# Two graph layers on Trainium2: u rolled by row tiles, weights issued by SyncE, and a new order of the pipeline

## The chip, the cores and the metric

The kernel runs on one core of one Trainium2 chip. Its engines are TensorE (PE), VectorE (DVE), ScalarE (ACT), GpSimd (POOL) and SyncE (SP), which here issues nearly all DMAs. The metric is device time in microseconds. Each engine works through its own queue in order; semaphores join them.

## The reference

For 128 graphs of 128 nodes and 384 features: masked attention with 12 heads, a residual and a layer norm, two layers of graph attention, a residual and a layer norm.

```python
scores = q @ k.T / sqrt(32) + beta * adj;  scores = where(adj > 0, scores, -9e15)
x = layernorm(x + softmax(scores) @ v)                # 12 heads
h = x
for l in range(2):
    u_left  = h @ (h @ W_left[l].T).T / sqrt(384)
    u_right = h @ (h @ W_right[l].T).T / sqrt(384)
    u = u_left * triu(adj, 0) + u_right * triu(adj, 1).T   # adj_tri + diag_mask; swapped adj_tri
    d = exp(u) * adj
    att = d / (sum(d, axis=2) + 1e-10)
    h = relu(layer_norm(att @ (h @ W_lin[l].T + b_lin[l]), ln_a[l], ln_b[l]))
out = layernorm(x + h)
```

## The kernel before

**Tiling.** Two graphs are a group (G = 2), so there are 64 groups. Every tile has 128 partitions. Graph attention works on the transposed u: partition j, free index i. Its 128 rows j fall into four row tiles of 32 (SQ = 32, NQ = 4).

**Two-part products.** Projections are made with values split in a high and a low part, each as three matmuls (L964 to L966, "split product"): q and k (`make_qk`, three blocks of 128 features), v (`make_v`, one for each graph), n (`make_n`, h times the left and right weights, three thirds) and hlin (`make_hlin`, one for each graph).

**Pipeline.** A step of the loop works on seven groups at once. The names in each engine's `body` are the offsets of the group: ahead (+1), now (0), behind (-1), leaving (-2), last (-3), past (-4), gone (-5). Each body is a hand-written list of calls, and its order is the order of the engine's queue. Steps -1 to 6 and the last six are written out, the others are a hardware loop. Where an engine's list begins is a convention: ACT's may begin at another place of PE's step.

**PSUM.** Eight banks hold everything that PE writes. `BANK_TILES` lists for each bank which tiles follow one another; `take` makes PE wait until the tile before is emptied (scores by DVE's `bias_scores`, n and q/k by ACT, u by the gates, context by ACT's `make_z`, the rest by DVE). Scores use four banks at once.

**From u to context.** `make_u` (L1053) multiplies h with n. n holds the right part in 128 columns and then the left part in 128. For row tile a it makes the 160 columns from 32a on, and writes them at the same columns of PSUM. `gate_u` (L822) multiplies them by `gate`, in four operations, one for each row tile, because the columns differ. `gate` comes from POOL (`gates`, L515): adjacency times a triangle `tri` that also holds the factor 1/sqrt(384). `add_u` (L829) adds left and right halves, 256 elements a partition for two graphs. `exp_gates` (L627) takes the exponential of u in place. `weigh` (L834) multiplies by the transposed adjacency and gives att. `context` (L1072) multiplies att with hlin and a column of ones; its last column is the row sum. For layer 0 all this is done in stage leaving, for layer 1 in stages last and past.

**Other chains.** The exponentials of the scores (L601) need the row maxima that `bias_scores` (L744) makes, and the free `row_sum` of the group before, told by the reciprocal in `scale_o` (L768). Probabilities, o, x1 and y are transposed in blocks of 32 by DVE and then moved through DRAM by `park` (four DMAs, L378) and `fetch` (one, L382) on SP. `affine` (L540, L542) is the last layer's scale and offset, on POOL.

**Start.** 27 chunks of weights go to staging tiles, odd ones issued by ACT, even ones by SP; ACT makes the high parts (L575), DVE the low parts (L694). POOL waits for the constants blin, ln0 and ln1 before its first `split_x` (L494), which gives xT_lo for the first q/k product.

Of the kernel before, what the change touches and what calls it, by code (L numbers as in the profile page):

```python
# [11 lines left out]
P = 128  # L12
# [4 lines left out]
G = 2  # L17
# [13 lines left out]

U_COLS = N + SQ
# [12 lines left out]
    [Tile("n", (0, 1), 3), Tile("hlin", (0, 0), 3), Tile("scores", (0,), 0), Tile("scores", (1,), 0)],  # L45
    [Tile("n", (0, 2), 3), Tile("qk", (2,), 0), Tile("scores", (0,), 0), Tile("scores", (1,), 0)],
    [Tile("hlin", (1, 0), 5), Tile("ctx", (1, 1), 5), Tile("scores", (0,), 0), Tile("scores", (1,), 0)],
    [Tile("scores", (0,), 0), Tile("scores", (1,), 0)],
    [Tile("n", (0, 0), 3), Tile("hlin", (1, 1), 5), Tile("n", (1, 0), 4), Tile("ctx", (0, 0), 3), Tile("oT",
     (1,), 1)],  # L50
    [Tile("qk", (0,), 0), Tile("hlin", (0, 1), 3), Tile("n", (1, 2), 4), Tile("u", (1,), 4)],
    [Tile("v", (1,), 1), Tile("ctx", (1, 0), 5), Tile("oT", (0,), 1), Tile("ctx", (0, 1), 3)],
    [Tile("v", (0,), 1), Tile("qk", (1,), 0), Tile("u", (0,), 3), Tile("n", (1, 1), 4)],
# [26 lines left out]
def residual_graph_blocks(nc, xT, x, adj, adjT, w, bqk_cols, bv_rows, beta_col, blin_rows, ln0_cols,  # L80
                          ln1_rows, out):
    ctx = ExitStack()
    with ctx:
# [12 lines left out]
        tri = sb("tri", [P, 2, N])  # L96
# [37 lines left out]
        adj1 = [sb(f"adj1_{l}", [P, 2, G, N]) for l in range(L)]  # L134
        gate = [sb(f"gate{l}", [P, G, 2, N]) for l in range(L)]
# [5 lines left out]
        gated = sb("gated", [P, G, 2, N])  # L141
# [119 lines left out]
        Q_SCALE = float(HD) ** -0.5  # L261

# [55 lines left out]
        def load_weights(engine, c0, c1):  # L318
            for c in range(c0, c1, 2):
                engine.dma_start(stage[c], w[:, c // FB, c % FB, :]).then_inc(stage_loaded[c // FB], 16)  # L320
# [20 lines left out]
        def _(sp):  # L341
# [99 lines left out]
            def more_weights(g, part):  # L441
                if g.first:
                    load_weights(sp, 0, CHUNKS)

            def body(ahead, now, behind, leaving, last, past, gone):
                if ahead: load_xT(ahead)
                if ahead: more_weights(ahead, 0)
                if behind: park_o(behind, 1)
# [705 lines left out]
```

## Time and profile before

| | us |
|---|---|
| median of 3 runs | 2582.53 (2580.93 to 2584.42) |
| the profiled execution | 2574.24 |
| its span, first to last instruction | 2572.5 |
| PE busy (matmul) | 2469.6 |
| DVE busy | 2284.9 |
| ACT busy | 1404.6 |
| POOL busy | 1019.0 |

Busy times are unions of instruction times. Matmuls are pipelined and their recorded times overlap, so what a block of matmuls costs is read from the start of its first to the start of the next block's first. In the chain that ended last PE has 91% of the span.

### The profile page before, as it was taken

How to read it: one execution, taken by the hardware profiler on the slowest of the kernel's cores; microseconds unless marked ns; L12 is line 12 of the kernel's file. 1: busy time of each engine (PE TensorE's matmuls, PEld its weight loads, DVE VectorE, ACT ScalarE, POOL GpSimd, SP SyncE). 2: the span in 40 equal slices, each digit the busy share in tenths (PEclk: the TensorE clock that was granted, in tenths of full speed). 3: DMA queues.
4: the chain of work that ended last, by engine and by line, in shares of the span. 5: the costliest groups of instructions: out<-in, count | busy, mean ns of one | idle time of the engine just before them, and what ended most of it. 6: DMA issues, size and time to landing. Idle time of an engine off the chain costs nothing.

```text
span 2572.5 us, 84893 instructions
## 1 busy us (share of the span) xinstructions
PE 2469.6 (96%) x26624; PEld 2315.1 (90%) x26624; DVE 2284.9 (89%) x7900; ACT 1404.6 (55%) x4764; POOL 1019.0 (40%) x1163
## 2 busy tenths in 40 slices
PE   3799999999999999999999999999999999999996
PEld 3799999999999999999999999999999999999985
DVE  4689999999999999999999999999999999999986
ACT  4455555555555555555555555555555555565542
POOL 0133343443443444434443443444433434434443
PEclk8899999999999999999999999999999999999998
DMA  5676676676676676676676676676676676676662
GB/s 163 205 222 207 207 220 203 201 227 200 205 227 197 204 231 197 201 230 198 204 233 195 204 234 194 204 233 196 203 232 195 203 230 199 202 226 201 201 197 67
DMA packets 373446, 527.25 MB, mean 205 GB/s; under 512 B 107408, under 2 KB 299408, under 8 KB 373392
## 3 DMA queue, kind: packets, MB, share of 16 engines
q1 hardware_dynamic: 370656, 523.01, 66.6%
q10 hardware_dynamic: 2736, 3.55, 0.4%
q8 instruction: 30, 0.49, 0.1%
q14 instruction: 24, 0.20, 0.0%
HBM read 299.90 MB, written 226.49 MB: 205 GB/s over the span
## 4 chain that ended last, share of the span: by engine, by line
PE 91%; DVE 3%; DMA 2%; issue 1%; ACT 1%; POOL 1%; SPq 0%; ACTq 0%; POOLq 0%; DVEq 0%
PE ps L964 24%; PE ps L965 23%; PE ps L966 23%; PE ps L1053 8%; PE ps L1072 7%; PE ps L1014 4%; PE ps L1027 4%; ACT scored L601 1%; DMA probsT<-probs_area 0%; DVE scored L744 0%; DMA ln<-in_ln 0%; SPq L378 0%; DVE scored L755 0%; DVE gated L822 0%; DMA h1T<-y_area 0%
## 5 line engine op out<-in xcount | busy, mean ns | idle before, releaser
L601 ACT ACTIVATE scored<-scored,neg_max 128x128 f32<-128x128 f32 x1536 | 594.9, 390 | 281.5 <-DVE inv_sum L768 279.9
L964 PE MATMUL ps<-hT_hi,w_lo 128*128 128x256 f32 x2304 | 662.6, 288 | 5.4 <-POOL hT_lo L530 5.4
L965 PE MATMUL ps<-hT_lo,w_hi 128*128 128x256 f32 x2304 | 644.5, 280 | 0.0
L966 PE MATMUL ps<-hT_hi,w_hi 128*128 128x256 f32 x2304 | 643.9, 279 | 0.0
L744 DVE CUSTOM_DVE_ANT_0 scored<-ps,bias 128x128 f32<-128x128 f32 x1536 | 351.9, 285 | 110.7 <-PE ps L1014 85.6
L964 PEld LDWEIGHTS ps<-hT_hi,w_lo 128*128 128x128 f32 x2304 | 433.1, 188 | 15.4 <-issue 6.8
L965 PEld LDWEIGHTS ps<-hT_lo,w_hi 128*128 128x128 f32 x2304 | 433.4, 188 | 8.5
L966 PEld LDWEIGHTS ps<-hT_hi,w_hi 128*128 128x128 f32 x2304 | 432.6, 188 | 0.0
L499 POOL TENSOR_TENSOR rstd<-var,half 128x2 f32<-128x2 f32 x128 | 88.4, 690 | 844.0 <-DVE var L900 498.1
L621 ACT ACTIVATE nT<-ps 128x512 f32<-128x512 f32 x384 | 227.3, 593 | 302.1 <-PE ps L966 301.8
L964 PE MATMUL ps<-xT_hi,w_lo 128*128 128x256 f32 x1152 | 342.9, 298 | 31.2 <-POOL xT_lo L494 30.5
L965 PE MATMUL ps<-xT_lo,w_hi 128*128 128x256 f32 x1152 | 325.0, 282 | 0.0
L966 PE MATMUL ps<-xT_hi,w_hi 128*128 128x256 f32 x1152 | 324.1, 281 | 0.0
L601 ACT ACTIVATION_READ_ACCUMULATOR scored<-scored,neg_max 128x1 f32 x1536 | 290.0, 189 | 0.0
L964 PE MATMUL ps<-w_hi,hT_lo 128*128 128x384 f32 x768 | 265.3, 345 | 0.0
L965 PE MATMUL ps<-w_lo,hT_hi 128*128 128x384 f32 x768 | 258.4, 336 | 0.0
L966 PE MATMUL ps<-w_hi,hT_hi 128*128 128x384 f32 x768 | 258.1, 336 | 0.0
L822 DVE TENSOR_TENSOR gated<-ps,gate 32x320 f32<-32x320 f32 x512 | 246.9, 482 | 10.9 <-PE ps L1053 5.8
L964 PEld LDWEIGHTS ps<-xT_hi,w_lo 128*128 128x128 f32 x1152 | 217.7, 189 | 40.1 <-issue 26.1
L627 ACT ACTIVATE u<-u 128x256 f32<-128x256 f32 x128 | 53.6, 419 | 349.8 <-DVE u L829 349.2
L755 DVE STREAM_TRANSPOSE scored<-scored 128x1536 f32<-128x1536 f32 x128 | 227.2, 1775 | 3.3 <-ACT scored L601 3.3
L965 PEld LDWEIGHTS ps<-xT_lo,w_hi 128*128 128x128 f32 x1152 | 217.7, 189 | 8.0
(96 smaller groups left out, 5695.0 us busy)
## 6 DMA issues: line engine op xcount, KB each, us to landing
probs_area<-scored SPq DMA_DIRECT2D x512, 192.0 KB, 3.4
probsT<-probs_area SPq DMA_DIRECT2D x128, 768.0 KB, 4.4
xT_raw<-in_xT SPq DMA_DIRECT2D x64, 384.0 KB, 3.3
adj<-in_adj SPq DMA_DIRECT2D x192, 128.0 KB, 2.2
o_area<-turned SPq DMA_DIRECT2D x512, 48.0 KB, 1.7
o<-o_area SPq DMA_DIRECT2D x128, 192.0 KB, 3.0
x_nat<-in_x SPq DMA_DIRECT2D x64, 384.0 KB, 3.2
x1T_area<-turned SPq DMA_DIRECT2D x256, 96.0 KB, 2.3
```

The lines of the kernel that those rows point to most:

```text
L601: last = nc.scalar.activation(scored[:, b, :, n], scored[:, b, :, n], ACT.Exp, bias=neg_max[:, b, n:n + 1], scale=-1.0, accum_out=row_sum[ ...
L621: nc.scalar.activation(nT[:, p].rearrange("p b s n -> p s b n"), ps[tile][:, :].rearrange("p (s b n) -> p s b n", s=2, b=G), ACT.Identity) ...
L744: last = nc.vector.tensor_tensor_reduce(out=scored[:, b, :, n], in0=ps[tiles[h]][:, blk * N:(blk + 1) * N].rearrange("p (c q) -> p c q", q ...
L755: nc.vector.transpose(squares, squares).then_inc(probs_turned.sem, 1)
L822: last = nc.vector.tensor_tensor(gated[rows].rearrange("p b s n -> p b (s n)")[:, :, cols], u_ps[rows, :, cols], gate[l][rows].rearrange(" ...
L964: nc.tensor.matmul(out_, a_lo, b_hi, start=start, stop=False)
L965: nc.tensor.matmul(out_, a_hi, b_lo, start=False, stop=False)
L966: return nc.tensor.matmul(out_, a_hi, b_hi, start=False, stop=stop)
L1014: last = nc.tensor.matmul(tiles[h][:, blk * N:(blk + 1) * N], qkT[rows, blk, 0, cols], qkT[rows, blk, 1, cols], start=True, stop=True, til ...
L1027: last = nc.tensor.matmul(tile[h * HD:(h + 1) * HD, blk * N:(blk + 1) * N], v[:, b, f:f + HD], probsT[:, b, :, blk * HB + h], start=True, ...
L1053: last = nc.tensor.matmul(tile[a * SQ:(a + 1) * SQ, b * GN + cols.start:b * GN + cols.stop], hT[:, a, b, p], nT[:, p, b].rearrange("p s n ...
L1072: nc.tensor.matmul(tile[:, 0:D + ONES], att[:, b], hlin[:, b], start=True, stop=True) \
```

## The change

It has five parts.

1. **u rolled.** `make_u` writes the 160 columns of every row tile from column 0 of the graph's place on. For row tile a, column c now stands for i = (32a + c) mod 128, and columns 128 to 159 hold the right part of the 32 columns whose left part is in columns 0 to 31. `gate_u` is one operation over all partitions, `add_u` adds only the last 32 columns to the first 32. The exponential reads `rolled` and writes `u` in the plain order: one operation for row tile 0, two for each of the others, each on 32 partitions. It also applies 1/sqrt(384) as its scale.
2. **The gate by DMA.** A third arrangement of the adjacency, `adj_rolled` (160 columns for each j), is prepared with the inputs and loaded straight into `gate`. POOL's `gates` then multiplies only the two blocks of 32 columns in which the diagonal lies. The load of the plain adjacency for the layers is dropped.
3. **New waits.** `gate_u` waits until the other layer's exponential has read `rolled`; `exp_gates` waits until the other layer's `weigh` has read `u`; the load of `gate` waits for `gate_u` instead of `gates`.
4. **Weights.** SP issues all chunks from the seventh on and the constants of the graph layers; ACT issues only three chunks and the attention's constants.
5. **Order.** The lists of all five engines and the banks are new. PE: v is made in the step before (stage ahead, not now), the scores of the second graph one step later (now, not ahead); the second hlin of layer 0 comes before u; layer 0's first hlin stands between the two contexts of layer 1.

```diff
-    [Tile("n", (0, 1), 3), Tile("hlin", (0, 0), 3), Tile("scores", (0,), 0), Tile("scores", (1,), 0)],
...
+    [Tile("scores", (1,), 1), Tile("scores", (0,), 0)],
...
-        gate = [sb(f"gate{l}", [P, G, 2, N]) for l in range(L)]
+        adj1 = [sb(f"adj1_{l}", [P, G, N]) for l in range(L)]
+        gate = [sb(f"gate{l}", [P, G, U_COLS]) for l in range(L)]
...
-                    sp.wait_ge(gate_ready[l].sem, apart(sp, g.value(gate_ready[l], 0)))
-                sp.dma_start(adj1[l][:, 0], adjT[g.index()]).then_inc(adj1_loaded[l].sem, 16)
-                sp.dma_start(adj1[l][:, 1], adj[g.index()]).then_inc(adj1_loaded[l].sem, 16)
+                    sp.wait_ge(u_gated[l].sem, apart(sp, g.value(u_gated[l], 0)))
+                sp.dma_start(adj1[l][:], adjT[g.index()]).then_inc(adj1_loaded[l].sem, 16)
+                sp.dma_start(gate[l][:], adj_rolled[g.index()]).then_inc(adj1_loaded[l].sem, 16)
...
-                    load_weights(sp, 0, CHUNKS)
+                    load_weights(sp, range(0, CHUNKS_QK, 2))
+                    load_weights(sp, range(CHUNKS_QK, CHUNKS))
+                    sp.dma_start(blin[:], blin_rows).then_inc(consts_loaded, 16)
+                    sp.dma_start(ln0[:], ln0_cols).then_inc(consts_loaded, 16)
+                    sp.dma_start(ln1[:], ln1_rows).then_inc(consts_loaded, 16)
...
-                for side in range(2):
-                    last = nc.gpsimd.tensor_tensor(
-                        gate[l][:, :, 1 - side], adj1[l][:, side],
-                        tri[:, side:side + 1, :].broadcast_to([P, G, N]), ALU.mult)
+                own = gate[l][:].rearrange("p b (a q) -> p b a q", q=SQ)[:, :, 0::NQ]
+                nc.gpsimd.tensor_tensor(own, own, tri[:, None].broadcast_to([P, G, 2, SQ]), ALU.mult) \
...
-                nc.scalar.activation(u[:], u[:], ACT.Exp).then_inc(exp_ready[l].sem, 1)
+                wait_layer_before(act, g, l, att_ready, 1)
+
+                for a in range(NQ):
+                    rows = slice(a * SQ, (a + 1) * SQ)
+                    if a:
+                        nc.scalar.activation(u[rows, :, 0:a * SQ], rolled[rows, :, N - a * SQ:N], ACT.Exp, scale=TEMPER)
+                    last = nc.scalar.activation(u[rows, :, a * SQ:N], rolled[rows, :, 0:N - a * SQ], ACT.Exp, scale=TEMPER)
+                last.then_inc(exp_ready[l].sem, 1)
...
-                for a in range(NQ):
-                    rows = slice(a * SQ, (a + 1) * SQ)
-                    cols = slice(a * SQ, a * SQ + U_COLS)
-                    last = nc.vector.tensor_tensor(gated[rows].rearrange("p b s n -> p b (s n)")[:, :, cols],
-                                                   u_ps[rows, :, cols],
-                                                   gate[l][rows].rearrange("p b s n -> p b (s n)")[:, :, cols], ALU.mult)
-                last.then_inc(u_gated[l].sem, 1)
+                wait_layer_before(dve, g, l, exp_ready, 1)
+                nc.vector.tensor_tensor(rolled[:].rearrange("p b n -> p (b n)"), ps[tile][:, 0:G * U_COLS],
+                                        gate[l][:].rearrange("p b n -> p (b n)"), ALU.mult) \
+                    .then_inc(u_gated[l].sem, 1)
...
-                nc.vector.tensor_tensor(u[:], gated[:, :, 0], gated[:, :, 1], ALU.add).then_inc(u_ready[l].sem, 1)
+                nc.vector.tensor_tensor(rolled[:, :, 0:SQ], rolled[:, :, 0:SQ], rolled[:, :, N:U_COLS], ALU.add) \
+                    .then_inc(u_ready[l].sem, 1)
...
-                            last = nc.tensor.matmul(tile[a * SQ:(a + 1) * SQ, b * GN + cols.start:b * GN + cols.stop],
+                            last = nc.tensor.matmul(tile[a * SQ:(a + 1) * SQ, b * U_COLS:(b + 1) * U_COLS],
...
-                if now: make_v(now, 0)
-                if now: make_v(now, 1)
+                if now: scores(now, 1)
...
+                if leaving: make_hlin(leaving, 0, 1)
                 if leaving: make_u(leaving, 0)
                 if now: attend(now, 0)
                 if ahead: scores(ahead, 0)
-                if leaving: make_hlin(leaving, 0, 1)
```

Three places show the order. The first is PE's loop around layer 0's u product (out of n in nT and x1T); L1027 and L1014 are attention's products of the groups now and ahead. Before:

```order
L965 MATMUL ps<-xT_lo,w_hi 128x256
L966 MATMUL ps<-xT_hi,w_hi 128x256
L988 REGISTER_ALU
L1053 MATMUL ps<-nT,x1T 32x160 x24
L1023 ISA
L1027 MATMUL ps<-probsT,v 32x128 x12
L988 REGISTER_ALU
L1014 MATMUL ps<-qkT 128x128 x12
L988 REGISTER_ALU
L964 MATMUL ps<-w_hi,hT_lo 128x384
```

And in the change:

```order
L974 MATMUL ps<-w_lo,hT_hi 128x384
L975 MATMUL ps<-w_hi,hT_hi 128x384
L1062 MATMUL ps<-nT,x1T 32x160 x24
L997 REGISTER_ALU
L1032 ISA
L1036 MATMUL ps<-probsT,v 32x128 x12
L997 REGISTER_ALU
L1023 MATMUL ps<-qkT 128x128 x12
L1048 REGISTER_ALU
L973 MATMUL ps<-hT_hi,w_lo 128x256
```

hlin (384 columns, out of hT) stood behind the scores and now stands ahead of u; behind the scores n follows at once.

The second is DVE's loop at layer 0's gates. Before:

```order
L840 TENSOR_TENSOR hlin<-ps,blin 128x384
L811 STREAM_TRANSPOSE turned<-x 128x4x96 x2
L856 BN_STATS stats<-z 128x6 x2
L859 BN_AGGR mv<-stats 128x2 x2
L816 REGISTER_ALU
L822 TENSOR_TENSOR gated<-ps,gate 32x2x160 x4
L267 REGISTER_ALU x2
```

And in the change:

```order
L868 BN_AGGR mv<-stats 128x2 x2
L849 TENSOR_TENSOR hlin<-ps,blin 128x384
L828 REGISTER_ALU
L831 TENSOR_TENSOR rolled<-ps,gate 128x320
L837 TENSOR_TENSOR rolled<-rolled 128x2x32
L774 STREAM_TRANSPOSE turned<-ps 128x384
L873 TENSOR_SCALAR den<-std 128x2
L876 RECIPROCAL inv<-den 128x2
```

The four gate operations are one; the addition, which stood behind a block of scores and `make_y`, follows it directly, and `make_y` (den, inv) comes after.

The third is ACT's loop at layer 0's exponential. Before:

```order
L634 ACTIVATE z<-ps,inv_att 128x384 x2
L586 REGISTER_ALU
L589 ACTIVATE qkT<-ps,bqk 128x256
L591 ACTIVATE qkT<-ps,bqk 128x256
L626 REGISTER_ALU
L627 ACTIVATE u<-u 128x256
L621 ACTIVATE nT<-ps 128x2x2x128 x2
```

And in the change:

```order
L596 ACTIVATE qkT<-ps,bqk 128x256
L631 REGISTER_ALU
L308 REGISTER_ALU
L638 ACTIVATE u<-rolled 32x256
L637 ACTIVATE u<-rolled 32x2x32
L638 ACTIVATE u<-rolled 32x2x96
L637 ACTIVATE u<-rolled 32x2x64
L638 ACTIVATE u<-rolled 32x2x64
L637 ACTIVATE u<-rolled 32x2x96
L638 ACTIVATE u<-rolled 32x2x32
L626 ACTIVATE nT<-ps 128x2x2x128 x2
```

The exponential keeps its place between the last q/k copy and the copies of layer 1's n, and is seven operations.

## Rows read from the trace of the kernel before

**Rows 1.** Stretches: us, busy (instructions) of PE, PEld, DVE, ACT, POOL, granted clock, DMA
```profile
1000.00:2000.00 1000.00, 991.86 (x10718) 932.94 (x10716) 918.18 (x3191) 563.21 (x1920) 411.52 (x464) 1.00 0.69 210
```

**Rows 2.** Waits of PE: line, what it waited for, us in total, times, longest
```profile
PE ps L964 <- POOL xT_lo L494: 30.5, 3, 25.2
PE ps L1072 <- issue: 22.2, 42, 1.8
```

**Rows 3.** Timeline of PE (start, us, what): first matmuls of layer 0's u
```profile
182.71 0.34 PE L1053 MATMUL ps<-nT,x1T 128*32 128x160 f32 x4
...
1150.86 0.34 PE L1053 MATMUL ps<-nT,x1T 128*32 128x160 f32 x4
...
1189.76 0.34 PE L1053 MATMUL ps<-nT,x1T 128*32 128x160 f32 x4
...
1227.88 0.34 PE L1053 MATMUL ps<-nT,x1T 128*32 128x160 f32 x4
...
2425.75 0.34 PE L1053 MATMUL ps<-nT,x1T 128*32 128x160 f32 x4
```

**Rows 4.** Timeline of DVE, POOL and PE: u to context in a long step, then a short one
```profile
1153.12 0.48 DVE L822 TENSOR_TENSOR gated<-ps,gate 32x320 f32<-32x320 f32 x1
...
1157.13 1.10 POOL L540 TENSOR_TENSOR res<-y,ln 128x384 f32<-128x384 f32 x1 [2.98 <-DVE y L876]
...
1157.27 1.24 DVE L829 TENSOR_TENSOR u<-gated 128x256 f32<-128x256 f32 x1
...
1159.78 0.87 DVE L834 TENSOR_TENSOR att<-u,adj 128x256 f32<-128x256 f32 x1
...
1160.75 0.56 PE L1072 MATMUL ps<-hlin,att 128*128 128x386 f32 x1 [0.51 <-issue]
...
1196.17 0.42 DVE L829 TENSOR_TENSOR u<-gated 128x256 f32<-128x256 f32 x1
...
1197.85 1.00 DVE L834 TENSOR_TENSOR att<-u,adj 128x256 f32<-128x256 f32 x1
...
1198.98 0.53 PE L1072 MATMUL ps<-hlin,att 128*128 128x386 f32 x1
```

**Rows 5.** Timeline of PE in short steps: behind u; hlin, n (three thirds), q/k
```profile
1191.41 0.40 PE L1027 MATMUL ps<-probsT,v 128*32 128x128 f32 x8
...
1209.04 0.34 PE L964 MATMUL ps<-w_hi,hT_lo 128*128 128x384 f32 x1
...
1210.60 0.28 PE L964 MATMUL ps<-hT_hi,w_lo 128*128 128x256 f32 x1
...
1216.96 0.28 PE L964 MATMUL ps<-xT_hi,w_lo 128*128 128x256 f32 x1
```

**Rows 6.** Groups by line and form: count | busy us, mean ns | idle before
```profile
L822 DVE TENSOR_TENSOR gated<-ps,gate 32x320 f32<-32x320 f32 x512 | 246.9, 482 | 10.9 <-PE ps L1053 5.8
L840 DVE TENSOR_TENSOR hlin<-ps,blin 128x384 f32<-128x384 f32 x256 | 142.1, 555 | 5.4 <-PE ps L966 3.2
L829 DVE TENSOR_TENSOR u<-gated 128x256 f32<-128x256 f32 x128 | 89.2, 697 | 0.1
...
L621 ACT ACTIVATE nT<-ps 128x512 f32<-128x512 f32 x384 | 227.3, 593 | 302.1 <-PE ps L966 301.8
L646 ACT ACTIVATE hT_hi<-h1T,ln 128x256 fp32r<-128x256 f32 x192 | 101.1, 595 | 5.9 <-DMA h1T<-y_area 4.8 <-PE ps L966 1.1
L627 ACT ACTIVATE u<-u 128x256 f32<-128x256 f32 x128 | 53.6, 419 | 349.8 <-DVE u L829 349.2
```

**Rows 7.** Timeline of the start: the first xT_lo, a wait of PE, the first u
```profile
23.27 1.80 POOL L494 TENSOR_TENSOR xT_lo<-xT_raw,xT_hi 128x768 fp32r<-128x768 f32 x1 [20.96 <-DMA ln<-in_ln]
...
92.77 0.60 PE L1014 MATMUL ps<-qkT 32*128 32x128 f32 x4 [5.42 <-DVE neg_max L744]
...
114.69 0.34 PE L1053 MATMUL ps<-nT,x1T 128*32 128x160 f32 x4
```

**Rows 8.** Timeline of SP at the end: the last store
```profile
2569.79 0.34 SPq L439 DMA_DIRECT2D out<-res  x1
```

More of the change, by code:

```diff
@@ L657, in body @@
             def body(ahead, now, behind, leaving, last, past, gone):
+                if past: relu_h1(past)
+                if now: copy_qk(now, 1)
+                if now: more_weights(now, 1)
+                if gone: make_z(gone, 1, 0)
+                if gone: make_z(gone, 1, 1)
+                if now: copy_qk(now, 2)
+                if now: more_weights(now, 2)
+                if last: exp_gates(last, 0)
+                if past: copy_n(past, 1, 0)
+                if past: copy_n(past, 1, 1)
+                if leaving: x1T_high(leaving, 0)
+                if last: make_z(last, 0, 0)
+                if last: make_z(last, 0, 1)
                 if leaving: x1T_high(leaving, 1)
@@ L908, in body @@
             def body(ahead, now, behind, leaving, last, past, gone):
-                if now: bias_scores(now, 1, 1)
+                if now: bias_scores(now, 0, 2)
+                if now: copy_v(now, 0)
+                if behind: scale_o(behind, 0)
+                if last: make_y(last, 0)
                 if behind: turn_o(behind, 1)
-                if behind: scale_o(behind, 0)
-                if now: bias_scores(now, 1, 2)
-                if last: make_y(last, 0)
+                if last: turn_y(last, 0)
@@ L914, in body @@
+                if last: turn_y(last, 1)
+                if gone: add_x1(gone, 0)
+                if now: copy_v(now, 1)
+                if now: bias_scores(now, 1, 0)
+                if gone: add_x1(gone, 1)
                 if ahead: split_x(ahead)
                 if ahead: more_weights(ahead, 0)
-                if last: turn_y(last, 0)
-                if last: turn_y(last, 1)
-                if gone: add_x1(gone, 1)
+                if behind: add_x(behind, 0)
                 if gone: norm2(gone)
+                if past: gate_u(past, 1)
@@ L920, in body @@
                 if now: turn_probs(now, 0)
-                if past: gate_u(past, 1)
+                if past: add_u(past, 1)
+                if now: bias_scores(now, 1, 1)
+                if gone: result(gone)
+                if past: copy_hlin(past, 1, 0)
                 if behind: scale_o(behind, 1)
+                if past: weigh(past, 1)
+                if behind: add_x(behind, 1)
+                if behind: norm0(behind)
+                if now: bias_scores(now, 1, 2)
+                if past: copy_hlin(past, 1, 1)
@@ L1123, in every_partition, with rolled_places @@
         return np.broadcast_to(a, (P,) + a.shape)
+    def rolled_places():
+        j, c = np.arange(N)[:, None], np.arange(U_COLS)[None]
+        first = j // SQ * SQ
+        i = (first + c) % N
+        left = first + c >= N
+        return np.where(left, i * N + j, j * N + i)
     weights = [rows_on_partitions(m) for m in (L0_gnn_Wq, L0_gnn_Wk, L0_gnn_Wv)]
```

146 lines of the change are left out of this document (61 added, 85 removed).

## The prediction

> **What bounds the kernel now.** First the table of stretches, since a pipeline of 64 groups is mostly its steady middle. Between 1000 and 2000 us PE is busy 991.86 of 1000 us at a granted clock of 1.00, VectorE (DVE) 918.18, ScalarE (ACT) 563.21, POOL 411.52 [rows 1]. PE sets the time there, and DVE, at 92%, has little room: where PE does wait, DVE is the likely cause.
>
> Then the waits of PE, and here the average misleads. Over the whole execution PE waits 22.2 us in 42 pieces in front of the context products (L1072), put down to "issue", which is no cause; the larger sum, 30.5 us for xT_lo, is three waits, one of them of 25.2 us, so it belongs to the start [rows 2].
>
> So I read single steps, from one u product of layer 0 to the next. One step runs from 1150.86 to 1189.76, 38.90 us, the next from 1189.76 to 1227.88, 38.12 us [rows 3]: same products, two lengths. From the third u product (182.71) to the sixty-first (2425.75) there are 58 steps in 2243.04 us [rows 3], 38.67 us each. If every one were as the short one, 58 x 0.55 = 32 us would go.
>
> What is late in a long step stands in the rows of both. The gates of u begin at 1153.12, the addition (L829) only at 1157.27, and it takes 1.24 us, while POOL runs its affine operation (L540) from 1157.13; the multiplication by the adjacency (L834) then ends at 1160.65, and the context product begins at 1160.75 after 0.51 us of idle. In the short step the addition takes 0.42 us and L834 ends at 1198.85, before PE wants it at 1198.98 [rows 4]. The "issue" wait is therefore a wait for att, the end of the chain u product, gates, addition, exponential, att, and the chain has no slack: a luckless overlap with POOL costs a step 0.5 to 0.8 us.
>
> **The change, part by part.**
>
> *PE's own work.* The u product writes the same 160 columns per row tile, only at other places; none is added. The new order parts one pair of context products and puts hlin between them. The bounds for that are zero (nothing is lost where two kinds of product meet) and 0.53 us, the whole recorded time of a context matmul [rows 4]; I take 0.05, since weights load beside running products (PEld is busy 932.94 us while PE is 991.86 [rows 1]). A step without waits is then 38.12 + 0.05 = 38.17 us.
>
> *The window from u to context.* Now it goes from the end of u, 1191.41, to 1198.98, 7.57 us [rows 4, 5], filled by probabilities times v, scores, one hlin and two thirds of n. One hlin takes 1210.60 - 1209.04 = 1.56 us, a third of n (1216.96 - 1210.60)/3 = 2.12 us [rows 5]. The change moves the second hlin ahead of u: the window shrinks to about 6.0 us. That is a cost, if the chain doesn't shrink too.
>
> *Gates on DVE.* Four operations on 32 partitions and 320 elements, 482 ns each, become one on 128 partitions and 320 elements. The nearest row is hlin, 384 elements from PSUM in 555 ns; so 0.49 us for 1.93, 1.44 us less, twice a step. The addition goes from 256 to 64 elements a partition: 697 ns on the mean, 420 undisturbed, to some 0.2 us; 0.5 us less, twice [rows 4, 6]. DVE goes from 0.918 x 38.67 = 35.5 to about 31.6 us a step, 83% of 38.17.
>
> *The exponential on ACT.* One operation of 256 elements, 419 ns, becomes seven on 32 partitions, 64 to 256 elements, 1024 in sum. No row has a ScalarE operation on 32 partitions. With 512 elements at 593 ns [rows 6] the slope is 0.68 ns an element and the fixed part 245 ns: 7 x 0.245 + 0.70 = 2.4 us. If neighbours overlap by 0.1 us it is 1.8; if each cost as much as the rearranging one of L646, 595 ns, 4.2 us. I take 2.2, because element counts and not partitions set the rows I have. ACT gains 3.6 us of work a step, 21.8 to 25.4, and stays at 67%.
>
> The row shows 419 ns for 256 elements, so most of a short operation is fixed. The Trainium skill ("VectorE: DVE Perf Modes", section on the TRN2 errata) says that ScalarE pays 224 cycles at 1.2 GHz per SBUF operation plus one per element, and advises tiles of at least 512 elements; that speaks against this very edit. By it one operation of 256 would take 400 ns (the trace has 419), and the seven, as an estimate from that page, 2.16 us, so the sum would stay as it is.
>
> *The chain against its window.* Gates 0.5, addition 0.2, exponential 2.2, att 0.42 to 1.0 [rows 4], four hand-overs of 0.1: 3.7 to 4.3 us, against 6.0. In DVE's order turn_o, make_y and one block of scores stand between addition and att, some 2.7 us that run beside the exponential. Slack at least 1.4 us, where there was none; the overlap with POOL is covered. The cover ends if the exponential exceeds some 3.5 us.
>
> *Other places in the new order.* I laid the DVE queue along PE's blocks, from the scores of item 1 on. A third of n needs the bank of layer 1's u (gates due 6.8 us in, done 5.4); the first q/k product that of hlin (10.5 against 9.4); context of layer 1 that of the scores (14.8 against 13.3); v that of n (30.4 against 29.8, this one freed by ACT). Slacks of 0.6 to 1.5 us, none negative. What goes next wrong would be one of these. On SyncE's queue the second probability fetch now stands behind the parking of o, some 26 to 32 us in, wanted at 35.7; the fetch of x1T waits for u and lands near 27, wanted at 29.7. The gate's load is 160 columns for 128: 32 KB more per layer and group, hidden. POOL loses 256-element gate work for 128 elements; it isn't the bound.
>
> *Steady term:* 58 x (38.67 - 38.17) = 29 us off. Bounds that I hold likely: 20 (0.15 a step for the parted pair) and 32 (no cost at all); with the far end of 0.53 only 2 us would be left, which the rival below covers.
>
> *Start.* PE begins when POOL's xT_lo starts at 23.27 behind the load of ln, which is the last of the start's loads [rows 7]. All bytes stay and all must land before POOL goes on; SyncE alone issues them in about 28 x 0.5 = 14 us, under the 23 that the data take. So nothing, plus or minus 1.5 us. Afterwards v runs in the step before and fills time in which PE waits, as the 5.42 us for scores' banks at 92.77 [rows 7]. Following the queues, n of group 0 starts 5.6 us earlier; u of group 0, at 114.69 now, would come at 110.7, with an hlin of 1.56 already done. I take 6 us off, bounds 0 and 10.
>
> *End.* After the last u product the same chain remains, to the last store at 2569.79 [rows 8]. Gates and addition give back 1.7 us, the exponential takes 1.8: 0, plus or minus 2.
>
> *Sum:* 29 + 6 + 0 = 35 us off. The profiled execution took 2574.24 us (span 2572.5): it becomes 2539.2. The median of three runs is 2582.53, 8.3 above it, and the same sum gives **2547.5 us**. Terms at their likely bounds: 2538 to 2557.
>
> **The rivals.**
>
> *A wait in a new place.* The long steps remain, because one of the narrow bank slacks above is used up by DVE. For it: DVE's additions stretch beside POOL (1.24 for 0.42 us [rows 4]), and I laid the queues out. Against it: 3.9 us of DVE work are gone per step. If 0.5 us a step stays, only the start is gained: 2576; if half of it, 2562.
>
> *ACT as the new bound of the chain (slower).* The seven operations cost as L646 does, 4.2 us. Then att of layer 1 is late on DVE by about 1 us, all behind it shifts, the later gates, exponential and att end 1.2 us after PE wants them. It decides at 3.5 us for the seven, 0.5 us each. Price: steps of 39.4, 58 x 0.7 = 41 us more, 6 back at the start: 2618. Against it: ACT's rows of plain operations lie below that.
>
> *The change of the start doesn't do what it says.* One queue issues 28 loads in place of two; if it or the later fetch of probabilities delays the first steps, the 6 us are lost and up to 3 more: 2553 to 2557, still faster.
>
> **How the numbers follow.** Forecast 0.70 (2538 to 2557), wait in a new place 0.13 (2560 to 2582), slower through ACT 0.08 and other slower mechanisms 0.04 (2590 to 2640), start lost 0.05. About 0.2%, 5.2 us, is what a measurement of this kernel can tell from no change: 2577.4 and below is faster. Half of the second case counts as faster: 0.81; the rest is same, 0.07; slower 0.12. The range from 2538 to 2577 leaves out the slower cases, a piece of the second and a little below.
>
> **What the next profile shows.** Right: steps from u to u all within 0.1 us of 38.17, no idle in front of context, DVE's gates near 0.49 us and addition near 0.2, DVE at 83%, ACT at 67%; first u product near 111. Wrong: seven exponentials over 3.5 us; idle of PE in front of n, q/k, v or context naming DVE or ACT; step lengths that alternate again; a first matmul after 26.7.

## The result, and the profile after

| | before | after |
|---|---|---|
| median, lowest to highest | 2582.02 us, 2580.93 to 2584.42 (4 runs) | 2536.55 us, 2533.8 to 2537.5 (4 runs) |
| profiled execution, its span | 2574.24, 2572.5 | 2537.5, 2535.8 |

The ratio is 0.9823, with a 95% interval of 0.9808 to 0.9838: 45.5 us, 1.8% faster. The forecast was 2547.5 with a range from 2538 to 2577. The direction and the mechanism held; the time lies 1.5 us below the range. Why is the main question of what follows, because the two profiled executions differ by 36.7 us, and the sum had given 35.

First the steady middle of the kernel after, in the form of [rows 1]: a stretch in us, its length, then busy us and instructions of PE, PEld, DVE, ACT and POOL, granted clock, DMA share, GB/s.

```profile
1000.00:2000.00 1000.00, 1000.00 (x10873) 937.33 (x10872) 825.83 (x3065) 647.93 (x2252) 362.54 (x419) 1.00 0.73 214
```

PE doesn't pause at all any more (991.86 before), at the same granted clock. DVE went from 918 to 826, ACT from 563 to 648.

The timeline of PE in the kernel after, the first matmuls of layer 0's u in five steps, as in [rows 3]:

```profile
176.95 0.48 PE L1062 MATMUL ps<-nT,x1T 128*32 128x160 f32 x8
...
1131.61 0.48 PE L1062 MATMUL ps<-nT,x1T 128*32 128x160 f32 x8
...
1169.80 0.48 PE L1062 MATMUL ps<-nT,x1T 128*32 128x160 f32 x8
...
1207.98 0.48 PE L1062 MATMUL ps<-nT,x1T 128*32 128x160 f32 x8
...
2391.77 0.48 PE L1062 MATMUL ps<-nT,x1T 128*32 128x160 f32 x8
```

2391.77 - 176.95 = 2214.82 us for 58 steps, 38.186 each, and every one of them is 38.18 or 38.19 long. The two lengths of [rows 3] are gone.

The chain of layer 0 from the gates to the context in the kernel after (start, duration, instruction, idle before), DVE, ACT, POOL and PE:

```profile
1133.52 0.49 DVE L831 TENSOR_TENSOR rolled<-ps,gate 128x320 f32<-128x320 f32 x1 [1.24 <-PE ps L1062]
1134.04 0.23 DVE L837 TENSOR_TENSOR rolled<-rolled 128x64 f32<-128x64 f32 x1
...
1136.13 0.29 DVE L756 CUSTOM_DVE_ANT_0 scored<-ps,bias 128x128 f32<-128x128 f32 x1
...
1136.77 0.42 DVE L843 TENSOR_TENSOR att<-u,adj 128x256 f32<-128x256 f32 x1
...
1134.38 0.42 ACT L638 ACTIVATE u<-rolled 32x256 f32<-32x256 f32 x1 [3.33 <-DVE rolled L837]
1134.81 0.26 ACT L637 ACTIVATE u<-rolled 32x64 f32<-32x64 f32 x1
1134.97 0.35 ACT L638 ACTIVATE u<-rolled 32x192 f32<-32x192 f32 x1
...
1136.11 0.24 ACT L638 ACTIVATE u<-rolled 32x64 f32<-32x64 f32 x1
...
1135.79 1.10 POOL L549 TENSOR_TENSOR res<-y,ln 128x384 f32<-128x384 f32 x1 [3.31 <-DVE y L885]
...
1139.26 1.46 PE L1081 MATMUL ps<-hlin,att 128*128 128x386 f32 x4
```

The gates take 0.49 us in place of the four operations of [rows 6], the addition 0.23, the seven exponentials 1136.11 + 0.24 - 1134.38 = 1.97 us. att is ready at 1137.19 and PE wants it at 1139.26: 2.07 us of slack, where there was none. POOL's affine operation now begins 1.5 us after the addition is over, because the addition no longer stands behind `make_y`, whose first operation releases POOL.

The waits of PE over the whole execution of the kernel after (what it waited for, us in total, times, longest), against [rows 2]:

```profile
PE ps L973 <- POOL xT_lo L507: 31.5, 4, 24.0
PE ps L1036 <- DMA probsT<-probs_area: 12.2, 6, 4.6
...
PE ps L1081 <- issue: 1.8, 1, 1.8
```

The 22.2 us in 42 pieces in front of the context are gone. What is left of some size belongs to the start and the end. The start and the end of the kernel after (timelines of POOL, PE and SP), against [rows 7, 8]:

```profile
22.02 1.80 POOL L507 TENSOR_TENSOR xT_lo<-xT_raw,xT_hi 128x768 fp32r<-128x768 f32 x1 [18.73 <-DMA ln<-in_ln]
...
109.04 0.34 PE L1062 MATMUL ps<-nT,x1T 128*32 128x160 f32 x4
...
2533.05 0.34 SPq L444 DMA_DIRECT2D out<-res  x1
```

So of the 36.74 us by which the last store comes earlier, 2243.04 - 2214.82 = 28.2 lie in the 58 steps, 182.71 - 176.95 = 5.8 before them, 2.8 behind them. The start of the kernel before isn't the same in every execution: in two more traces of it that u product stands at 180.99 and 181.55, so the gain there is 4.0 to 5.8.

### The profile page after: what moved, and what is told of

It reads as the page before. It is cut to its first block, busy times and chain, and to the rows that moved or that the text cites. A ratio compares the mean times of both kernels' runs of the same rounds, so it can differ in the third digit from the quotient of the medians.

```text
span 2535.8 us, 85263 instructions
## 1 busy us (share of the span) xinstructions
PE 2461.4 (97%) x26624; PEld 2301.1 (91%) x26624; DVE 2034.1 (80%) x7516; ACT 1599.0 (63%) x5532; POOL 891.8 (35%) x1038
## 4 chain that ended last, share of the span: by engine, by line
PE 92%; DMA 3%; SPq 1%; DVE 1%; ACT 1%; issue 1%; POOL 1%; POOLq 0%; DVEq 0%; ACTq 0%
PE ps L973 24%; PE ps L975 23%; PE ps L974 23%; PE ps L1062 8%; PE ps L1081 6%; PE ps L1023 4%; PE ps L1036 4%; DMA probsT<-probs_area 1%; SPq L383 1%; DMA o<-o_area 1%; SPq L325 0%; DMA probs_area<-scored 0%; ACT scored L606 0%; DMA ln<-in_ln 0%; DVE scored L767 0%
## 5 line engine op out<-in xcount | busy, mean ns | idle before, releaser
L638 ACT ACTIVATE u<-rolled 32x256 f32<-32x256 f32 (+3 forms) x512 | 164.1, 321 | 215.3 <-DVE rolled L837 215.3
L507 POOL TENSOR_TENSOR xT_lo<-xT_raw,xT_hi 128x768 fp32r<-128x768 f32 x64 | 124.1, 1939 | 497.5 <-DVE xT_hi L726 478.8
L973 PE MATMUL ps<-w_hi,hT_lo 128*128 128x384 f32 x768 | 277.7, 362 | 0.0
```

The source lines that it names most:

```text
L507: nc.gpsimd.tensor_tensor(xT_lo[:], xT_raw[:], xT_hi[:].bitcast(F32), ALU.subtract) \
L638: last = nc.scalar.activation(u[rows, :, a * SQ:N], rolled[rows, :, 0:N - a * SQ], ACT.Exp, scale=TEMPER)
L973: nc.tensor.matmul(out_, a_lo, b_hi, start=start, stop=False)
```

## The experiments

"Before" is the kernel before, run beside each experiment on the same chip. Four groups were run on four chips; before had a median of 2584.9, 2585.7, 2586.3 and 2574.0 us on them. Each experiment is compared by its ratio to the one beside it. A step is always from one u product of layer 0 to the next, and the 58 steps are those from the third to the sixty-first.

### The kernel before, twice more: what its spread is made of

> The kernel before once more, unchanged. In its first profile 58 steps from the third to the sixty-first u product took 2243.04 us, a mix of steps of 38.90 and 38.12 us, and that execution (2574.24 us) lay 8 us under the timed ones. Theory A (the number of long steps changes from execution to execution): the time of this profile differs from 2574.24 by 0.78 us for every long step more or fewer; a profile of 2582 has about 10 more long steps, so nearly all are long. Theory B (the 8 us lie at the start, at the end, or outside the span): the mix of steps is as in the first profile, and the difference is found elsewhere.

No edit. Measured 2582.56 us (2574.75 to 2587.58, 10 runs), ratio 0.9995 (0.9984 to 1.0006). Its profiled execution was the fastest of the ten, 2574.75.

> The kernel before, unchanged, a third time. Two profiles of it took 2574.24 and 2574.75 us, with 16 or so short steps among 58, while its timed executions took 2575 to 2590. Theory A (the number of long steps changes by chance from execution to execution): time and number of long steps of this profile go together at 0.78 us a step; at 2582 us there are some 52 long steps, at 2587 no short ones. Theory B (the profiled execution differs from the timed ones in another way): the profile shows more time than its long steps explain, or again 2574 us with 42 long ones, below all the timed ones.

No edit, the chip of 2574.0: 2574.41 us (2567.18 to 2577.54, 10 runs), ratio 1.0001 (0.999 to 1.0011); its profiled execution took 2576.5, 2 above the median.

The three traces of this kernel hold 17, 15 and 16 short steps (under 38.3 us) among 58, one or two between, and otherwise long ones of 38.8 to 38.95. They lie within 2.3 us of each other, while all runs together reach from 2567.2 to 2589.8. Long and short steps follow one another in another order in each trace, and a step is above 38.3 us exactly when DVE's addition of layer 0 takes over 1 us (L829): so in all 126 steps above 38.3 us of the three traces, and in none of the 48 below.

Neither theory is decided by this. No profiled execution was near 2582 us, so that slower executions have more long steps was not seen; and that a profiled execution differs from the timed ones fits the first two traces (8 us under the median), but not the third, which is 2 above it. What this says of the forecast stands below.

### Half of the change: u rolled, in the order, banks and load issues of before

```diff
-                for a in range(NQ):
-                    rows = slice(a * SQ, (a + 1) * SQ)
-                    cols = slice(a * SQ, a * SQ + U_COLS)
...
+                nc.vector.tensor_tensor(rolled[:].rearrange("p b n -> p (b n)"), ps[tile][:, 0:G * U_COLS],
+                                        gate[l][:].rearrange("p b n -> p (b n)"), ALU.mult) \
+                    .then_inc(u_gated[l].sem, 1)
...
-                nc.scalar.activation(u[:], u[:], ACT.Exp).then_inc(exp_ready[l].sem, 1)
+                    last = nc.scalar.activation(u[rows, :, a * SQ:N], rolled[rows, :, 0:N - a * SQ], ACT.Exp, scale=TEMPER)
```

> The rolled u, its gate and its seven exponentials alone, in the order, the banks and the weight loads of before. Theory A (the chain from u to att had no slack and the shorter chain gives it some): gates 0.49 us for 1.99, addition 0.2, exponential 2.0 beside 1.35 us of DVE work: the chain shrinks from 7.5 to about 5.9 us in a window of 7.6, every step becomes short (38.13 us), start as before: 2539 to 2543 us. Rival (the seven exponentials give back what the gates save, the order brings the gain): long steps stay, 2575 to 2585 us.

Measured 2570.72 us (2569.33 to 2572.4), ratio 0.9948 (0.9932 to 0.9965), between the two expectations. Steps of mostly 38.4 to 38.74, against an expected step without waits. One step in the timelines of DVE, POOL, ACT and PE of this kernel:

```profile
1111.87 0.87 DVE L882 TENSOR_SCALAR y<-z,mv,inv 128x384 f32<-128x384 f32 x2
1112.65 1.04 DVE L834 TENSOR_TENSOR rolled<-rolled 128x64 f32<-128x64 f32 x1
...
1112.52 1.09 POOL L542 TENSOR_TENSOR res<-y,ln 128x384 f32<-128x384 f32 x1 [2.50 <-DVE y L882]
...
1113.73 0.42 ACT L635 ACTIVATE u<-rolled 32x256 f32<-32x256 f32 x1 [4.89 <-DVE rolled L834]
...
1115.72 1.08 ACT L623 ACTIVATE nT<-ps 128x512 f32<-128x512 f32 x2
...
1116.38 0.92 PE L1078 MATMUL ps<-hlin,att 128*128 128x386 f32 x2 [0.27 <-ACT nT L623]
```

The addition of 64 elements, 0.22 us in this kernel where nothing is beside it, takes 1.04 beside POOL's operation: 0.82 us more, and the 256-element addition of [rows 4] loses 0.82 too (1.24 for 0.42). A loss that doesn't depend on the operation's size speaks against two engines that share a rate, and for an operation that stands still until POOL's is over; the experiment with POOL's operation in pieces, below, tests it. The overlap with POOL is therefore not gone by the roll alone. Then the exponentials, 1.97 us in place of 0.42, hold up the copy of n behind them in ACT's queue, whose bank the context wants. att itself is in time. The waits of PE of this kernel have it as

```profile
PE ps L1078 <- ACT nT L623: 10.1, 32, 1.0
```

The expectation had looked for PE waiting for att, and not for what is queued behind the longer exponential. These 10.1 us are less than half of what the 58 steps take beyond 38.15 us each, 24 in sum; the rest is not in any wait that the view shows.

### The other half: the order and the banks alone

All banks and all five lists are those of the kernel after; gates, exponential and load issues are those of before.

```diff
-    [Tile("n", (0, 1), 3), Tile("hlin", (0, 0), 3), Tile("scores", (0,), 0), Tile("scores", (1,), 0)],
...
+    [Tile("scores", (1,), 1), Tile("scores", (0,), 0)],
...
```

> The new order and banks alone, with the four gate operations, the full addition, the one exponential, POOL's gates and the weight loads of before. Theory A: the window from u to context is 6.0 us and the chain is 2.0 + 0.4 + 2.7 + 0.4 to 1.0, also about 6, and DVE at 93% uses up the bank slacks of 0.6 to 1.5 us: PE waits again, steps of 38.4 to 39.4 us, 2550 to 2600 us. Rival (the order brings the gain, rolling is not needed): steps of 38.2 us, 2535 to 2542 us.

Measured 2608.52 us (2608.36 to 2609.85), ratio 1.0095 (1.0078 to 1.0112): slower than before, and 8.5 us above the range expected, while the steps, 39.24 to 39.31 long, are within theirs. The waits of PE in this kernel:

```profile
PE ps L967 <- POOL xT_lo L497: 31.9, 3, 24.8
PE ps L967 <- DVE hlin L843: 20.7, 58, 0.5
PE ps L967 <- DVE gated L825: 10.4, 57, 1.2
```

Both new waits stand at slacks that the prediction named: the third of n behind the gates of u (four operations again, 1.98 us), q/k behind the copy of hlin. Each occurs in nearly every step. They add up to 31 us; the 58 steps took 2278.1 us, 63 more than after's 2214.8, so half of it is time that the waits view does not show. The first u products stand at 108.81 and 178.13, near after's 109.04 and 176.95: the gain at the start comes from the order.

Roll alone 0.5% off, order alone 0.95% on, both together 1.8% off. Neither half has its value without the other. That the roll frees DVE and the order needs a free DVE fits the two waits of the order alone, both for DVE.

### Is POOL's operation the cause of the long steps?

Two edits of the kernel before. In the first, layer 0's addition stands directly behind its gates, ahead of `make_y`:

```diff
                 if leaving: gate_u(leaving, 0)
+                if leaving: add_u(leaving, 0)
...
-                if leaving: add_u(leaving, 0)
```

> The kernel before with one line moved: layer 0's addition of the halves of u directly behind its gates on DVE, ahead of a block of scores and of make_y. All the same work. Theory A (a long step is the addition, stretched from 0.42 to 1.24 us beside POOL's affine operation, which starts only after make_y): the addition is out of POOL's way, most steps are short, 2541 to 2550 us. Rival (the chain is long because of DVE's sheer work, or att's multiplication stretches just as much): long steps stay, 2575 to 2583 us.

Measured 2552.92 us (2550.5 to 2556.29), ratio 0.9875 (0.9859 to 0.9892). The additions take 426 ns on the mean (697 in [rows 6]), PE no longer waits for "issue" in steady steps, but only 3 of the 58 are 38.15 long, 20 are 38.25 to 38.27 and 35 are 38.33 to 38.37. So the time is 3 us above the range of theory A, and half of the rival is true: the hold has gone to the next operation of the same kind. DVE and POOL of this kernel:

```profile
1149.36 0.99 DVE L834 TENSOR_TENSOR att<-u,adj 128x256 f32<-128x256 f32 x1
...
1149.06 1.01 POOL L542 TENSOR_TENSOR res<-res,ln 128x384 f32<-128x384 f32 x1
```

In the second, POOL's two affine operations are each cut in four of 96 elements, and nothing else changes:

```diff
-                nc.gpsimd.tensor_tensor(res1[:, b], y[:, b], ln1[:, 0], ALU.mult).then_inc(y_scaled.sem, 1)
+                for k in range(4):
+                    c = slice(k * D // 4, (k + 1) * D // 4)
+                    last = nc.gpsimd.tensor_tensor(res1[:, b, c], y[:, b, c], ln1[:, 0, c], ALU.mult)
+                last.then_inc(y_scaled.sem, 1)
```

> The kernel before, with POOL's affine operations of 384 elements each cut into four of 96; the same values are computed, and POOL works longer in sum. In the kernel before, DVE's addition beside an affine operation took 1.24 us for 0.42, whether it lost the start by 0.14 us or not; rolled, with 64 elements for 256, it took 1.04 for 0.20: the same 0.83 us more. Theory C (a DVE operation with two inputs from SBUF waits until POOL's running operation ends; nothing is shared meanwhile): it now waits for at most one short operation of about 0.4 us, the addition takes 0.5 to 0.8 us, few steps are long, 2544 to 2560 us. Rival (the two engines share a rate, so more POOL time costs more): the addition takes 1.2 us or more in every step, 2582 to 2592 us.

Measured 2545.69 us (2544.25 to 2547.56), ratio 0.9847 (0.9831 to 0.9864): 40 us off, without the roll and in the old order. All 58 steps are 38.15 or 38.16. Groups by line and form of this kernel (count | busy us, mean ns | idle before):

```profile
L834 DVE TENSOR_TENSOR u<-gated 128x256 f32<-128x256 f32 x128 | 62.8, 491 | 0.1
...
L542 POOL TENSOR_TENSOR res<-y,ln 128x96 f32<-128x96 f32 x512 | 205.7, 431 | 182.5 <-DVE y L881 182.5
```

POOL spends more on this multiplication (four times 0.43 us against the 1.10 of [rows 4]), and the kernel is faster: what hurt was the length of one operation, not the sum. The longest addition takes 0.62 us (46 of the 128 take 0.61 or more), no more than one short operation's hold, and the mean of 0.49 is just under the expected 0.5 to 0.8. Under the rival, a shared rate, it would have been 1.2 or more.

The ends fit as well. In the long step of [rows 4] POOL's operation ends at 1157.13 + 1.10 = 1158.23 and the addition at 1158.51, 0.28 later; in the moved-up kernel it is 1150.07 and 1150.35, again 0.28; in the rolled kernel 1113.61 and 1113.69, 0.08 for 64 elements. In the kernel after, att ends at 1137.19, 0.30 after POOL's 1136.89; having come late into POOL's operation it lost nothing. Meanwhile `bias_scores`, with one input in PSUM and one in SBUF, took its usual 0.29 at 1136.13. The Trainium skill (SBUF — State Buffer, section "Who interferes with whom") says that a VectorE instruction with two SBUF inputs contends with a GpSimd instruction that reads SBUF, and calls the shared port pair an exclusive lock. That the first has it for the whole instruction and the other fully blocks, it states where it speaks of VectorE's two-port modes; these rows, whose held operations end 0.08 to 0.28 us after POOL's, show the same of additions and multiplications with two SBUF inputs. The prediction would have been sharper by it.

The page also says that issue order, and not the operation, decides who blocks. A race between the two is the likely reason for the two lengths of step. POOL's operation in the short step of [rows 4], in the kernel before:

```profile
1196.03 1.44 POOL L540 TENSOR_TENSOR res<-y,ln 128x384 f32<-128x384 f32 x1 [2.98 <-DVE y L876]
```

It starts 0.14 us before the addition in the long step (1157.13, 1157.27) and 0.14 in the short one (1196.03, 1196.17), yet in the short one POOL's takes 1.44 us, not 1.10, and the addition its 0.42. Both follow from `make_y` at a fixed distance: its first operation releases POOL, and the addition stands behind its second in DVE's queue. In the trace of before the distance is 0.14 us in both outcomes, to within 0.01, and POOL is recorded first in both, so the recorded starts do not tell which of the two gets the port; by what it is decided stays open. It costs the loser 0.34 us when POOL loses and 0.82 when DVE does.

### Where does the exponential become the bound?

The kernel after with 4, then 8 more exponentials for each layer (32 partitions, 256 elements, into a tile that nothing reads) ahead of the seven:

```diff
+                for k in range(4):
+                    nc.scalar.activation(spare[0:SQ, k], rolled[0:SQ, :, 0:N], ACT.Exp, scale=TEMPER)
```

> The changed kernel, with four more exponentials of 256 elements on 32 partitions ahead of the seven in each layer, written to a tile that nothing reads. The seven take 1.97 us there, so this makes about 3.2 us. Prediction's threshold of 3.5 us, and att of layer 0 is ready 2.07 us before PE wants it: no wait, steps of 38.19 to 38.3 us, 2536 to 2544 us. Rival (layer 1's exponential, which delays the scores' exponentials and copies behind it, has less room): steps of 38.5 us or more, over 2555 us.

Measured 2544.05 us (2542.46 to 2545.73), ratio 0.9843 (0.9827 to 0.986), at the upper end of what was expected. All steps stay at 38.18 to 38.19, and the last of them begins at 2388.35; what is longer than after's lies behind it, in the end.

> As the one with four more, but eight more: about 4.5 us for the exponential of each layer. Beyond the threshold of 3.5 us: PE waits in front of layer 0's context and of layer 1's context (bank), 1.5 to 2.6 us a step, 2620 to 2690 us. Rival (ACT at 80% still absorbs it): under 2560 us.

Measured 2609.1 us (2607.7 to 2612.76), ratio 1.0097 (1.008 to 1.0114). Steps of mostly 39.06 to 39.16, 0.91 more on the mean. ACT, DVE and PE in one step of it:

```profile
1140.88 2.55 ACT L635 ACTIVATE spare<-rolled 32x256 f32<-32x256 f32 x8
...
1145.32 0.42 DVE L845 TENSOR_TENSOR att<-u,adj 128x256 f32<-128x256 f32 x1 [1.67 <-ACT u L640]
...
1148.77 0.92 PE L1083 MATMUL ps<-hlin,att 128*128 128x386 f32 x2 [0.43 <-DVE neg_max L758]
```

Eight extra take 2.55 us, the whole sequence 4.4 (att can begin at 1145.32), and with four extra it takes 3.2. The edge lies between, as the 3.5 of the prediction does. What breaks is not att itself: `weigh` holds up DVE's queue, the score maxima behind it come late, and the context of layer 1 waits for their bank (60 waits, 29.8 us in sum, of the 52.6 by which the 58 steps are longer than after's). That bank was one of the named slacks. The price was below the 2620 to 2690 expected.

### Smaller parts

The two contexts of layer 1 together again, in the kernel after:

```diff
-                if leaving: make_hlin(leaving, 0, 0)
                 if past: context(past, 1, 1)
+                if leaving: make_hlin(leaving, 0, 0)
```

> The changed kernel with layer 1's two context products together again, as before, and layer 0's first hlin behind them. Steps are 38.19 us there against 38.12 for the short ones of before. If the parted pair costs those 0.06 us: steps of 38.12 us, 4 us less in sum, 2532 to 2534 us. Rival (it is another meeting of products, or hlin of graph 1 isn't ready in time for the second context, 0.7 us early): no gain, 2536 to 2545 us.

Measured 2539.18 us (2536.92 to 2540.4), ratio 0.9824 (0.9807 to 0.984), steps of 38.22 to 38.23 and not 38.12. Parting that pair is not what costs the 0.03 to 0.06 us by which after's steps exceed the shortest of before. What does was not found.

The kernel after with the weights issued by ACT and SP in turn, as before:

```diff
-                    load_weights(sp, range(0, CHUNKS_QK, 2))
-                    load_weights(sp, range(CHUNKS_QK, CHUNKS))
...
+                    load_weights(sp, 0, CHUNKS)
...
+            load_weights(act, CHUNKS_QK + 1, CHUNKS)
```

> The changed kernel with the weights and constants issued as before, by ACT and SyncE in turn. In the changed kernel the first matmul starts at 23.97 us, against 25.21 before. If the single queue brings that: first matmul near 25.2, all 1.2 us later, 2537 to 2539 us. Rival (the first loads and the first copies of ACT, done 5 us earlier with the single queue, carry the shorter start): 3 us or more later, over 2540 us.

Measured 2535.6 us (2535.39 to 2539.82), ratio 0.981 (0.9795 to 0.9825), first matmul at 24.19, u products at 108.93 and 175.97. Neither expectation came: the issue by SP alone brings nothing that can be measured.

### A version that beats both

POOL starts its first `split_x` only when all constants are loaded [rows 7], though that operation reads none of them. In the kernel after, the wait is moved to where they are first read:

```diff
             nc.gpsimd.sem_inc(pool_consts, 1)
-            pool.wait_ge(consts_loaded, 48)
...
             def affine(g, b):
+                if g.first:
+                    pool.wait_ge(consts_loaded, 48)
```

> The changed kernel; POOL waits for the constants of the graph layers only ahead of their first use, no longer ahead of the first xT_lo. The first matmul waits for nothing else than xT and the q/k weights, so it starts near 12 us in place of 24. DVE's bias then waits for the load of adj, which lands near 22, and 12 low parts of weights follow: the scores' maxima begin 7 us earlier. 2528 to 2531 us. Rival (the start is bound by the 23 us that all loads take): 2535 to 2538 us.

Measured 2529.43 us (2527.11 to 2529.97), ratio 0.9778 (0.9765 to 0.9791). The interval lies wholly under that of after (0.9808 to 0.9838). The first matmul starts at 14.23, 2 us later than expected, u products at 100.96 and 168.57, 8 us earlier than after's. POOL, then PE, of this kernel:

```profile
11.09 2.99 POOL L506 TENSOR_TENSOR xT_lo<-xT_raw,xT_hi 128x768 fp32r<-128x768 f32 x1 [7.80 <-DVE xT_hi L727]
...
14.23 0.55 PE L974 MATMUL ps<-xT_hi,w_lo 128*128 128x256 f32 x1 [14.23 <-POOL xT_lo L506]
```

And the same in the kernel before, together with the operation cut in four:

> The kernel before, with POOL's affine operations cut in four and the early first xT_lo, and nothing of the change: no rolled u, old order, old issue of weights. Steps of 38.15 us as with the cut alone (2545.7), and the start 7 to 9 us shorter: 2536 to 2539 us, as fast as the changed kernel. Rival (in the old order the start is bound by scores and probabilities, not by the first product): 2542 to 2546 us.

Measured 2545.58 us (2543.2 to 2547.76), ratio 0.9842 (0.9829 to 0.9856): nothing beyond the cut, against an expected 2536 to 2539, and what the rival said. The first matmul starts at 23.72, 1.2 us earlier than with the cut alone, and the third u product at 180.36, no earlier (180.21). POOL and ACT of this kernel (ACTq: its queue issues a DMA):

```profile
17.78 5.80 POOL L493 TENSOR_TENSOR xT_lo<-xT_raw,xT_hi 128x768 fp32r<-128x768 f32 x1 [15.46 <-DVE xT_hi L720]
...
11.60 0.84 ACTq L576 DMA_DIRECT2D ln<-in_ln  x1
...
13.77 3.42 ACT L581 ACTIVATE w_hi<-probsT 128x384 fp32r<-128x384 f32 x8
```

ACT issues loads until 12.44 us and only then makes the first high parts; DVE's low parts and xT_hi follow late. With the issue by SP, in the version above, ACT had them at

```profile
7.09 2.59 ACT L581 ACTIVATE w_hi<-probsT 128x384 fp32r<-128x384 f32 x6 [1.62 <-DMA probsT<-in_w]
```
 
In the kernel before `split_x`, with two SBUF inputs itself, then takes 5.80 us beside DVE's low parts (also two inputs), against the 1.80 of [rows 7]: DVE runs nine of them in a row from 17.61 to 21.91, and POOL's operation ends at 23.58, 1.67 after the last. So the first product can't start much earlier here. That the issue by SP, worth nothing alone, is what makes the earlier `split_x` pay is not shown: the two kernels differ in order, too, the rival of this run (scores and probabilities bound the start in the old order) fits as well, and the earlier `split_x` with the new order and the old issue was not run.

## Why the prediction was right or wrong, point by point

- **PE sets the time; the "issue" wait is a wait for att without slack: right.** Cutting POOL's operation, which touches neither PE nor the gates, takes all of it away.
- **"A luckless overlap with POOL costs a step 0.5 to 0.8 us": right in size, half read.** It was taken as luck between two engines; it is one operation that holds the port against another, and shortening that one alone gives 1.5 of the 1.8%.
- **Length of a step without waits, 38.17: right**, 38.186 measured; the pair put together again takes 38.22, so parting it costs nothing. The 0.05 taken for the parted pair was the wrong reason for a right number.
- **Gates 0.49, addition 0.2, exponentials 2.2: right**, 0.485, 0.203, 1.97. DVE 83% and ACT 67%: 83 and 65. Slack "at least 1.4 us": 2.07. The exponential's 2.2 was a choice between 1.8 and 4.2 without a row for it on 32 partitions, so that it is close is in part luck.
- **Bank slacks named, none negative: right.** With old gates or longer exponentials three of them went wrong: n behind the gates, q/k behind hlin, the context of layer 1 behind the score maxima.
- **Start 6: right**, 5.8, or 4.0 to 5.8 by the traces of the repeats. One reading was slack: PE begins when POOL's xT_lo ends (23.27 + 1.80, first matmul at 25.21), not when it starts. **End 0: 2.8 off**, beyond its 2 us.
- **The bounds were added up wrongly.** With 0.15 us a step for the parted pair the steady term is 58 x 0.40 = 23, not 20; and the terms at their low bounds, 20 + 0 - 2 = 18, give 2564.5, where the prediction has 2557. This touches the upper end, not the one that was missed.
- **Sum 35 off the profiled execution, 2539.2: right**; 2537.5 measured.
- **The step that failed:** "The median of three runs is 2582.53, 8.3 above it, and the same sum gives 2547.5." This takes the distance between the profiled execution and the median for a constant of the measurement, which the change keeps. After the change it is -1.0 us, and for the kernel before it was +8.3 here, +7.8 and -2.1 in the repeats. So it isn't a constant. The 11 us between forecast and result are 8.3 for this offset, 1.0 for the one of after, and 1.7 for terms of the sum, mostly the end.

What the offset was is shown in part. The kernel before with nothing but POOL's affine operations in pieces is 40 us faster by the median, but its 58 profiled steps are only 2243.04 - 2212.89 = 30.2 us shorter, and its profile lies 0.4 us above its median. In the nine kernels whose profiled steps all lie within 0.5 us (after, and eight of the experiments) the median is between 1.0 us below and 2.3 above the profile. So the offset went with the long steps.

How it arises is inferred. Steps of two lengths are 0.78 us apart, and 8.3 / 0.78 is some 10 or 11 more long steps in the median than in the profiled execution. If all 58 were long, the time would be 182.7 + 58 x 38.9 + 148.5 = 2587 us, near the highest that was measured on any chip (2589.8). Such steps end with the change, so the median would lose them too. But every trace taken of this kernel shows 15 to 17 short ones, and none of a run above 2577 us was at hand; of the 2.3 us between the first and the third trace only 1.4 lie in the steps, with 1.2 less before them and 2.0 more behind, so start and end vary as well. The lower level on the fourth chip, 2574.0, would be the same race falling the other way more often; that is not shown either. That the profiled execution of this kernel differs from the timed ones in some other way is not excluded.

Of the prediction's rivals, none came in the kernel after. The range was wrong at its lower end: it began at 2538, 1.2 us below the plain sum against the profile, as if that sum were nearly out of reach.

## What to carry to other kernels

Where a trace shows steps of two lengths and the timed runs spread over more than a few us, the two may belong together, so carry the forecast as steps x length and not as profile plus an offset. Here the runs of before spread over 10 to 13 us on two chips but only over 4 to 5 on two others, against 1.5 to 5 for the kernels with steps of one length, so the spread is a hint and the steps have to be looked at. Look for a VectorE operation with two SBUF inputs that starts next to a long GpSimd operation reading SBUF, above all if both follow the same instruction at a fixed distance; cutting the GpSimd operation in four was a few lines for 1.5%. When an operation is made longer on an engine off the bound, list what stands behind it in its queue and which bank that frees: here this, and not the operation's own result, was what PE waited for in nearly all steady steps.

## What the runs showed of the hardware that was not expected

- A VectorE operation with two SBUF inputs loses the same time, 0.82 us, to POOL's operation whether it has 256 elements (0.42 to 1.24) or 64 (0.22 to 1.04), and ends 0.08 to 0.28 us after POOL's. The other way round, a POOL operation with two SBUF inputs took 5.80 us for 1.80 beside nine such VectorE operations in a row. The recorded starts do not tell which of the two has the port.
- In the kernel after, ScalarE operations on the same 32 partitions overlap by 0.1 us (1134.81 with 0.26 us, the next at 1134.97), while one that begins on other partitions starts only when the one before has ended (1134.38 + 0.42, the next at 1134.81).
- A multiplication on POOL of 384 elements takes 1.1 us, and one of 96 elements 0.43: cutting it in four costs 0.6 us of POOL's time.
- The medians of the kernel before were 2582.0 to 2586.3 us in all groups of runs but one, and 0.4% less, 2574.0 and 2574.4, on the chip of that one.
